# Other weights for where attention steps lie beside a graph network's stages

## The edit

Six weights change. Hops, aggregation and convolution get smaller ones, the message blocks a larger one, and so does the first part of the last attention a smaller one.

```diff
                 elif b < B:
-                    then(w=5)
+                    then(w=3.2)
...
-                        then(("hop_a", c, k), w=1.5)
-                        then(("hop_b", c, k, 0), ("hop", c, k, 0), w=1)
-                        then(("hop_b", c, k, 1), ("hop", c, k, 1), w=1)
+                        then(("hop_a", c, k), w=0.5)
+                        then(("hop_b", c, k, 0), ("hop", c, k, 0), w=0.5)
+                        then(("hop_b", c, k, 1), ("hop", c, k, 1), w=0.5)
...
                 for g in range(4):
-                    then(("aggregate", a, g))
+                    then(("aggregate", a, g), w=0.4)
...
-                    then(("conv2", a, j), *extra, w=0.6)
+                    then(("conv2", a, j), *extra, w=0.2)
...
                 for u in units:
-                    then(*u, w=0.4)
+                    then(*u, w=1)
```

## The computation

```python
x = _layernorm(x + _L0_gnn_ref(x, adj, ...))   # relu(x W0 + (adj x) W1 + b)
x = _layernorm(x + _L1_gnn_ref(x, adj, ...))   # conv (17 taps), messages exp(-dist)*mask @ msg, GRU gates
x = _layernorm(x + _L2_gnn_ref(x, adj, ...))   # attention, 4 heads, scores from adj
x = _layernorm(x + _L3_gnn_ref(x, adj, ...))   # 3 hops: curr = adj_norm @ curr
...
    A = jnp.exp(-dist) * mask
    msg = jax.nn.relu(x @ w_msg.T + b_msg)
    x_nmp = jnp.einsum('bnm,bmd->bnd', A, msg)
...
    scores = s_left[:, :, None, :] + s_right[:, None, :, :] + adjacency[..., None] * we
    scores = jax.nn.leaky_relu(scores, negative_slope=0.2)
    attn = jax.nn.softmax(scores, axis=2)
    agg = jnp.einsum('bijh,bjhd->bihd', attn, h).reshape(B, N, D)
...
    for k in range(1, K):
        curr = jnp.einsum('bnm,bmo->bno', adj_norm, curr)
        out = out + conv_w[k] * curr
```

## The kernel as it stood

| what | value |
|---|---|
| time, median of 3 runs (lowest, highest) | 2349.27 us (2347.29, 2350.49) |
| the profiled execution: its time, its span | 2346.58 us, 2344.8 us |
| busy: PE, DVE, ACT | 1671.9, 1337.1, 1292.7 us (71%, 57%, 55%) |
| mean granted TensorE clock | 0.846 |
| 770 to 780 us (hops): PE, DVE, ACT busy, clock | 10.00, 4.75, 3.91 us, 1.00 |
| 910 to 920 us (message blocks): PE, DVE, ACT busy, clock | 8.23, 7.57, 7.08 us, 0.91 |
| attention products on PE (L644, R from work and h) | 150.3 us, 4096 instructions |
| ScalarE: attention's leaky step, exponential, copy (L1068, L1074, L941) | 1147, 1145, 1012 ns each, 256 of each |

### One profiled run, no edit

The page is one execution under the profiler, slowest core; times in us unless marked ns, Lnnn a source line. Parts: engine busy times, 40 slices in busy tenths (PEclk is TensorE's granted clock), DMA queues, the critical chain, the costliest instruction groups (busy, mean ns, idle before and its releaser), DMA issues. The chain is left out here.

```text
span 2344.8 us, 40964 instructions
## 1 busy us (share of the span) xinstructions
PE 1671.9 (71%) x16627; PEld 1190.6 (51%) x16627; DVE 1337.1 (57%) x2992; ACT 1292.7 (55%) x1833; POOL 150.8 (6%) x174
## 2 busy tenths in 40 slices
PE   3775787596875878668776787757687586866765
PEld 2424634485344753467434674347643485435755
DVE  2455566564664656655655565655566555666653
ACT  2245657655556546554566555664556655567750
POOL 0000000002000100001000010000200002000011
PEclk8897788797977988879888788888889787988978
DMA  3002101021011110112001120010200011001000
GB/s 121 6 9 86 51 10 37 28 73 37 10 37 37 56 37 10 37 37 73 19 10 36 38 81 10 21 43 29 73 19 25 30 46 55 19 10 37 29 10 10
DMA packets 35364, 84.46 MB, mean 36 GB/s; under 512 B 5067, under 2 KB 16873, under 8 KB 35049
## 3 DMA queue, kind: packets, MB, share of 16 engines
q1 hardware_dynamic: 33160, 74.50, 9.3%
q0 software_dynamic: 2016, 7.34, 1.1%
HBM read 77.64 MB, written 4.19 MB: 35 GB/s over the span
## 5 line engine op out<-in xcount | busy, mean ns | idle before, releaser
L1068 ACT ACTIVATE work<-work,sl 128x1024 f32<-128x1024 f32 x256 | 291.1, 1147 | 467.7 <-DVE zmax L1377 467.3
L1377 DVE CUSTOM_DVE_ANT_0 work<-escore,sr 128x1024 f32<-128x1024 f32 x256 | 309.4, 1218 | 63.0 <-ACT sr L941 36.4
L864 PE MATMUL QB<-ident,work 128*128 128x128 f32 x2048 | 303.8, 300 | 50.9 <-ACT work L1074 50.9
L1074 ACT ACTIVATE work<-work,ebias 128x1024 f32<-128x1024 f32 x256 | 293.1, 1145 | 44.0 <-DVE ebias L1394 44.0
L864 PEld LDWEIGHTS QB<-ident,work 128*128 128x128 f32 x2048 | 263.5, 156 | 84.6 <-ACT work L1074 57.3
L941 ACT ACTIVATE work<-QB 128x1024 f32<-128x1024 f32 x256 | 259.0, 1012 | 6.8 <-PE QB L864 6.8
L683 PE MATMUL QA<-ident,x 128*128 128x128 f32 x192 | 46.3, 421 | 191.6 <-DVE x L1185 119.0
L1160 DVE TENSOR_TENSOR side<-side 128x512 f16<-128x512 f32 (+1 forms) x144 | 107.9, 750 | 100.9 <-ACT side L941 100.3
L603 POOL TENSOR_SCALAR rstd<-mv 128x8 f32<-128x8 f32 x32 | 16.9, 528 | 2138.8 <-DVE mv L1174 2138.8
L644 PE MATMUL R<-work,h 128*32 128x128 f32 x4096 | 150.3, 309 | 2.2 <-ACT work L941 1.1
L644 PE MATMUL QA<-c_hi,t_hi 128*128 128x128 f16 x768 | 134.6, 223 | 6.3 <-DVE c_lo L1437 6.3
(11 more groups left out here) (231 smaller groups left out, 4074.9 us busy)
## 6 DMA issues: line engine op xcount, KB each, us to landing
side<-in_adj SPq DMA_DIRECT2D x64, 512.0 KB, 3.3
escore<-in_adj SPq DMA_DIRECT2D x64, 512.0 KB, 3.3
side<-in_x SPq DMA_DIRECT2D x8, 512.0 KB, 4.1
out<-x POOLq DMA_DIRECT2D x8, 512.0 KB, 4.0
x<-in_x POOLq DMA_DIRECT2D x6, 512.0 KB, 4.7
work<-in_L_gnn_conv_w SPq DMA_DIRECT2D x1, 1088.0 KB
x<-in_x SPq DMA_DIRECT2D x2, 512.0 KB, 5.9
work<-in_L_gnn_w_ih SPq DMA_DIRECT2D x1, 384.0 KB
```

What stands on the lines that cost most here:

```text
L864: last = pe.transpose(q[:, col(j)], zbuf[:, h, col(j)], ident[:, :])
L1068: act.activation(zbuf[:, h, :], zbuf[:, h, :], ACT.Prelu, bias=sl2[:, b % 2, t, h:h + 1], scale=1.0, alpha=SLOPE2) .then_inc(S["leaky_made ...
L1074: act.activation(zbuf[:, h, :], zbuf[:, h, :], ACT.Exp, bias=ebias[:, t, h:h + 1], scale=1.0, accum_out=rsum[:, t, h:h + 1]) .then_inc(S[" ...
L1377: dve.tensor_tensor_reduce(out=zbuf[:, h, :], in0=e, in1=sr[:, h, :], scale=1.0, scalar=-3e38, op0=add, op1=mx, accum_out=zmax[:, t, h:h + ...
```

## Measured

The kernel now needs 0.68% more time.

The changed kernel takes 2365.37 us (median of 3 runs, 2364.0 to 2366.44) against 2349.27 us: ratio 1.0068, 95% interval 1.005 to 1.0086. The forecast was 2339 us. In the later comparisons the kernel before took 2350.9 us (19 runs) and 2351.07 us (13 runs).

What follows compares the result with a forecast made beforehand. TensorE was taken to bound hops and convolution, a VectorE-ScalarE loop the message blocks. 2349 - 21 (seven graphs) + 10 (last attention) gave about 2339 us, 8 times in 10 between 2305 and 2375 us.

Steps and rivals of the forecast that it cites:

- net 3 us a graph: Middle graphs: about 10.4 us saved in hops, aggregation and convolution, less 7.3 us added in the message blocks.
- the average of 0.7 us: Message blocks: each added quarter step costs some 0.7 us on average, so 10.4 more add 7.3 us.
- the rest up by 1.3: Middle graph's parts other than hops, aggregation, convolution and message blocks: together they get 1.3 more quarter steps.
- the estimate of 0.89 us a quarter: Hops, aggregation, convolution: a quarter costs TensorE 0.59 us of transposes and 0.29 us of products; 11.7 fewer save 10.4 us.
- The last attention: Has no message blocks; hops go from 25 to 15 quarters, some ten move where ScalarE sets the pace: about 10 us lost.
- The clock: Message blocks begin at clock 0.58; denser TensorE work may hold it up, giving some microseconds more, outside the sum.
- The rival, ScalarE saturated in the blocks: Message blocks with about one quarter each grow by 14 us instead of 7, about 2380 us; chance of slower overall 0.33.

## Afterwards

### Why the prediction was wrong

The prediction was a gain of 21 us over seven graphs taken as alike, minus 10 us for the last attention; the kernel became 16 us slower. What moved are quarter steps: each attention is cut into 64 of them, and the weights share out 62 among the parts of the other layers.

- **The main cause is the first graph, which the sum did not treat apart.** It has no hops beside it, so its 62 quarters are shared out otherwise than in the middle graphs. With the new weights beside the first attention alone the kernel took 2362.6 us against 2350.9: +11.7 of the 16 us. Crowded message blocks are not the main cost there: with the places up to the convolution kept and quarters moved from it (10 to 3), and two from what follows, into the blocks (9 to 18), the kernel took 2350.6 us against 2351.1; by its one trace they may cost up to 4 us. With the new places up to the convolution and the old weights behind it, it took 2371.4 us (+20.3). So the loss comes in with the places ahead of the convolution.
- **How those places cost.** Set against that kernel with the old places and crowded blocks, the changed kernel's aggregation gave up three quarters and got only 1 us shorter, while the adjacency, a chain in which TensorE, ScalarE and VectorE wait for each other, got about 5 us longer with one quarter fewer. ScalarE's order shows one cause, for 2.8 of those 5 us: an attention step that waits 2.43 us for VectorE moved in front of the adjacency's first rounding, which started 8.6 instead of 5.8 us after the step before the chain. Its input, TensorE's first transposes (234.40, 1.07 us), was there at 235.5 us; the rounding began at 240.55. The Trainium skill, "Perfetto Trace Analysis", section "Tensor Engine Instruction (MATMUL, LD_WEIGHTS)", states that ScalarE and VectorE run strictly in order. This trace agrees: the input lay ready for 5.1 us while attention steps ran ahead of the rounding. A second such place is the gap from the convolution to the first block, 6.6 us against 4.4 before: a copy and an exponential of the attention (339.43 to 341.47 us) now stand in front of the first block. Where a given quarter lands there follows from the count of quarters before it: with the old places and crowded blocks, 31 instead of 27 quarters ahead of the convolution, the gap was 2.2 us. What makes up the rest of the adjacency's growth is not shown.
- **The middle graphs: the step "net 3 us a graph" fell; it measured nothing.** With the new weights beside attentions 1 to 6 alone the kernel took 2350.5 us against 2350.9. Fewer quarters beside hops, aggregation and convolution, with the gap to the first block, saved 12.5 us; 10.4 were forecast. The blocks grew by 9.4 us instead of 7.3: the dense pace is as read from the sparse blocks (2.0 to 2.3 us with a score, 3.0 us with an exponential), but two preparations of score tiles, where there were none, and a second finishing step fall into them as well, which the average of 0.7 us left out (the prediction named the preparation, without a price). And the quarters that went to all other parts ("the rest up by 1.3") were priced at nothing, while the adjacency alone grew by 3.7 us: it got one quarter more, and heavier ones, three exponentials and a tile preparation where there had been one exponential.
- **Moving the adjacency's quarters out did not bring that back.** Put beside the aggregation that follows, they left the adjacency 8.4 us shorter and the aggregation 9.3 us longer (2366.1 us in all). TensorE is then idle for 5.6 us of the aggregation: the estimate of 0.89 us a quarter, from TensorE's busy time, was too low there.
- **The last attention: right in sign, too large.** 10 us were forecast; alone it took 2353.5 us against 2350.9, +2.6 us, which the times alone do not tell from zero; the traces show 3.2 us behind the last projection (198.1 against 194.9). ScalarE, which was to set the pace, is busy for 96.9 of these 198.1 us.
- **The clock: the effect came in the blocks, the gain did not.** There the granted clock rose from 0.79 to 0.93, but the pace per block stayed at 2.0 to 3.0 us, that of the loop between VectorE and ScalarE. In the hops it fell from 1.00 to 0.92: their first 8 us now run at 0.50 and 0.76, behind 4 us in which TensorE had 0.30 us of work. By an estimate from these clocks, 38.3 us at 0.92 hold the TensorE work of 35.2 us at 1.00, so this ate about 3 us of what the hops saved: six quarters fewer at 0.89 us are 5.3 us, and 2.8 us came.
- **The rival, ScalarE saturated in the blocks (+14 us each), fell too:** ScalarE is busy for 40.6 of 49.0 us there, the blocks grew by 9.4 us, and the middle graphs lose nothing.

Left open: how the +20.3 us split up that the new places ahead of the convolution cost with the old weights behind it. The quarters left over for later also lengthen the convolution there (55.8 us against 51.3 before). Of the 16 us, about 2 are not covered by the three parts in the times, and runs of one kernel spread by more (2346.6 to 2353.8 us); in the traces, counted from the first projection on, the parts add up to 13.5 of 13.9 us.

### What to carry to other kernels

When independent work is woven into in-order queues by weights, price a piece by the stretch it lands in and by what stands next behind it, not by the busy time of one engine: here six quarters fewer beside the hops gave back 2.8 us instead of 5.3, as a stretch at half clock moved into them, while four moved from the adjacency to the aggregation took 8.4 us out of the one and put 9.3 us into the other. Sum the first, the middle and the last round separately; a round that lacks a stage gets another allocation from the same weights. A change of weights also shifts which piece lands where, so the heavy ones (preparing a tile, finishing a tile) have to be followed one by one.

### What was not expected of the hardware

The start of the program, the same instructions in every kernel here, does not always take the same time. The attention's first score began at 199.5 us in the kernel before, at 203.0 us after and at 204.0 us with the first attention changed; the first five quarters stand alike in all of them. From 198 to 208 us the clock granted to TensorE was 0.98 (nearly all of it at 2.4 GHz) before and 0.50 (1.2 GHz) after. It is not the change that does this: the kernel with the adjacency's quarters moved out starts just as the changed one, and had a clock of 0.91 there, its first score at 200.7 us and its first projection at 216.1 us against 222.1; and with the last attention alone changed, the clock was 0.50. The window before (busy us and instructions of PE, PEld, DVE, ACT, POOL, then clock, DMA share, GB/s):

```profile
198.00:208.00 10.00, 4.70 (x19) 1.52 (x18) 4.74 (x9) 4.98 (x5) 0.00 (x0) 0.98 0.00 0
```

The same window after:

```profile
198.00:208.00 10.00, 7.77 (x21) 2.95 (x22) 3.99 (x5) 2.24 (x3) 0.00 (x0) 0.50 0.00 0
```

In the first ScalarE is busy for 4.98 us, in the second, waiting for TensorE, for 2.24 us. So the two profiled executions differ by 19.9 us where the medians differ by 16.1. Of these, 5.9 us lie ahead of the first projection and were not counted for the change. Where the weights are the same, the lengths of later graphs agree between runs within about 3 us.
